# Two networks in one block, with the second network's weights prepared during the first

## The edit

Both networks' programs are put one behind the other in a single block, and the meeting of all engines between them is gone. The buffers of network two overlay those of network one, so the engines now wait on network one's semaphores where they take such a buffer over; TensorE also gives the first credits for network two's buffers itself. Weights 6 to 8 (first layer of network two) are loaded and split in the last iteration but one (one in each of steps 1, 2 and 3), weights 9 to 11 (second layer) in the last iteration (two in step 2, one in step 3). For this ScalarE's and GpSimd's loops are one iteration shorter and the iteration is written out. The last group's normalisation moves behind two copies of n_wh on ScalarE, its residual sum into VectorE's first step of network two, and the store of the last but one group's x1 into network two's program.

```diff
-SPLIT_WITH = {1: (6,), 2: (7, 8), 3: ()}
+
+
+SPLIT_EARLY = {1: (6,), 2: (7,), 3: (8,), 4: ()}
+SPLIT_LATE = {1: (), 2: (9, 10), 3: (11,)}
...
+        done = Done(w_hi_ready=w_hi_ready, w_lo_ready=w_lo_ready, x_loaded=x_loaded, adj_loaded=adj_loaded,
+                    hT_lo_ready=hT_lo_ready, max_done=max_done, proj_out=proj_out, ctx_done=ctx_done,
+                    proj_psum=proj_psum, o_ready=o_ready, res_o_ready=res_o_ready, scaled_ready=scaled_ready,
+                    x1_ready=x1_ready, res_loaded=res_loaded, c_shift_ready=c_shift_ready, c_shift=c_shift, c_rstd=c_rstd)
...
+        def weight_halves(i):
+            hi = (w_hi[0], w_hi[1], shared.next_hi, shared.second_hi)[i // 3]
+            lo = (w_lo[0], w_lo[1], shared.next_lo, shared.second_lo)[i // 3]
+            return hi[:, i % 3], lo[:, i % 3]
...
-                    sp.wait_ge(w_hi_ready, i - 5)
-                    sp.wait_ge(w_lo_ready, i - 5)
+                    before = i - 6 if i < 9 else i - 3
+                    sp.wait_ge(w_hi_ready, before + 1)
+                    sp.wait_ge(w_lo_ready, before + 1)
                 sp.dma_start(raw[i], weights[i]).then_inc(w_loaded[i], 16)
...
+            for i in range(6, 9):
+                load_weights(i)
             turn(last - 1, lambda s: load_x(0, s, x1_g))
-            for i in range(6, 9):
+            for i in range(9, 12):
...
-                out = w_hi[:, i] if i < 6 else shared.next_hi[:, i - 6]
-                act.activation(out.rearrange("p t n -> p (t n)"), raw[i], ACT.Copy
+                if i == 9:
+                    act.wait_ge(proj_psum, after(iters - 1, 1, 6, 6))
+                hi, _ = weight_halves(i)
+                act.activation(hi.rearrange("p t n -> p (t n)"), raw[i], ACT.Copy
                                ).then_inc(w_hi_ready, 1)
...
-            with act.Fori(0, iters - 1) as it:
+            with act.Fori(0, iters - 2) as it:
                 for k in (1, 2, 3, 4):
                     step(it, k)
+            for k in (1, 2, 3, 4):
+                step(iters - 2, k, split=SPLIT_EARLY[k])
             for k in (1, 2, 3):
-                step(iters - 1, k, final=True, split=SPLIT_WITH[k])
-            c_normalise(iters - 1, 3)
...
-                lo, hi = (w_lo[:, i], w_hi[:, i]) if i < 6 else (shared.next_lo[:, i - 6], shared.next_hi[:, i - 6])
+                if i == 9:
+                    pool.wait_ge(proj_psum, after(iters - 1, 1, 6, 6))
+                hi, lo = weight_halves(i)
...
+            pe.wait_ge(first.hT_lo_ready, after(iters - 1, 3, 1, 2))
+            pe.sem_inc(hT_hi_ready, 1)
+            pe.sem_inc(hT_lo_ready, 1)
+            pe.sem_inc(wh_hi_ready, 2)
+            pe.sem_inc(wh_lo_ready, 2)
+            pe.sem_inc(lin_out, 1)
+            pe.wait_ge(first.w_hi_ready, 9)
+            pe.wait_ge(first.w_lo_ready, 9)
+            pe.wait_ge(first.max_done, after(iters - 1, 3, G, G))
+            pe.wait_ge(adj_loaded[0], 16)
             transpose_adj(0).then_inc(oT_psum, 1)
+            pe.wait_ge(first.proj_out, after(iters - 1, 3, 6, 6 + 3))
             for ht in range(KT):
                 factor(0, 0, ht)
             linear(0, 0, 0)
...
             transpose_o(0, 1)
             scores(0, 0)
             pe.wait_ge(ones_ready, 4)
+            pe.wait_ge(first.ctx_done, after(iters - 1, 3, G, G))
             step(0, 0)
-            pe.wait_ge(w_hi_ready, 3)
-            pe.wait_ge(w_lo_ready, 3)
+            pe.wait_ge(first.w_hi_ready, 12)
+            pe.wait_ge(first.w_lo_ready, 12)
...
-            for i in range(3):
-                sp.dma_start(w_raw[:, i, :], weights[9 + i]).then_inc(w_loaded[i], 16)
             for s in range(STREAMS):
+                sp.wait_ge(first.x_loaded[s], 16 * (iters + 1))
                 sp.sem_inc(x_loaded[s], 16)
+                sp.wait_ge(first.adj_loaded[s], 16 * (iters + 1))
                 sp.sem_inc(adj_loaded[s], 16)
+            sp.wait_ge(first.x1_ready, after_group(iters - 1, 0, G, G))
+            sp.dma_start(x_g[x_g.shape[0] - 2], x_out[0][:]).then_inc(shared.x1_stored[0], 16)
             load_res(0, 0)
             sp.wait_ge(last_summed, G)
             load_res(0, 1)
...
+            def normalise_last():
+
+                act.wait_ge(first.c_shift_ready, after(iters - 1, 3, G, G))
+                for b in range(G):
+                    last = act.activation(ctx_o[1][:, b, :], ctx_o[1][:, b, :], ACT.Identity,
+                                          bias=first.c_shift[:, b:b + 1], scale=first.c_rstd[:, b:b + 1])
+                last.then_inc(first.res_o_ready, 1)
...
-            act.sem_inc(hT_hi_ready, 1)
-            act.sem_inc(wh_hi_ready, 2)
             copy_adjT(0, 0)
-            for ht in range(KT):
-                act.wait_ge(w_loaded[ht], 16)
-                act.activation(second_hi[:, ht].rearrange("p t n -> p (t n)"), w_raw[:, ht, :], ACT.Copy
-                               ).then_inc(w_hi_ready, 1)
-                factor_high(0, 0, ht)
+            factor_high(0, 0, 0)
+            factor_high(0, 0, 1)
+            normalise_last()
+            factor_high(0, 0, 2)
...
+            pool.wait_ge(first.res_o_ready, after_group(iters - 1, 1, 1, 1))
+            pool.wait_ge(shared.x1_stored[1], 16 * iters)
...
-            for i in range(3):
-                pool.wait_ge(w_hi_ready, i + 1)
-                pool.tensor_tensor(second_lo[:, i].rearrange("p t n -> p (t n)"), w_raw[:, i, :],
-                                   second_hi[:, i].rearrange("p t n -> p (t n)").bitcast(F32), ALU.subtract
-                                   ).then_inc(w_lo_ready, 1)
...
+            def last_residual():
+
+                dve.wait_ge(first.res_loaded[1], loads_until(iters - 1, 1))
+                for b in range(G):
+                    dve.wait_ge(last_shifted, b + 1)
+                    dve.scalar_tensor_tensor(out=x_out[1][:, b, :], in0=x_out[1][:, b, :], scalar=0.0,
+                                             in1=x_res[1][:, b, :], op0=ALU.max, op1=ALU.add
+                                             ).then_inc(last_summed, 1)
...
+                if opening:
+                    last_residual()
...
-            dve.sem_inc(hT_lo_ready, 1)
-            dve.sem_inc(wh_lo_ready, 2)
-            dve.sem_inc(lin_out, 1)
+            factor_low(0, 0, 0)
             make_sides(0, 0)
-            for ht in range(KT):
+            for ht in range(1, KT):
                 factor_low(0, 0, ht)
-            for b in range(G):
-                dve.wait_ge(last_shifted, b + 1)
-                dve.scalar_tensor_tensor(out=x_out[1][:, b, :], in0=x_out[1][:, b, :], scalar=0.0,
-                                         in1=x_res[1][:, b, :], op0=ALU.max, op1=ALU.add
-                                         ).then_inc(last_summed, 1)
             linear_bias(0, 0, 0)
-            step(0, 0)
+            step(0, 0, opening=True)
...
+        one = network_one(nc, ctx, shared, x, adj, weights, rows, columns, consts, x1)
+        two = network_two(nc, ctx, shared, one, x1, adj, weights, out)
+        block = ctx.enter_context(nc.Block())
...
+        @block.tensor
+        def _(pe):
+            one.tensor(pe)
+            two.tensor(pe)
+
+        @block.scalar
+        def _(act):
+            one.scalar(act)
+            two.scalar(act)
```

More of the change, by code:

```diff
@@ L1 @@
+from collections import namedtuple
 from contextlib import ExitStack
@@ L87, with __init__ @@
 PROJECTIONS = [(0, LEFT), (0, RIGHT), (1, LEFT), (1, RIGHT), (0, SELF), (1, SELF)]
+class Program:
+    def __init__(self, sync, tensor, scalar, gpsimd, vector, done=None):
+        self.sync, self.tensor, self.scalar, self.gpsimd, self.vector = sync, tensor, scalar, gpsimd, vector
+        self.done = done
+Done = namedtuple("Done", "w_hi_ready w_lo_ready x_loaded adj_loaded hT_lo_ready max_done proj_out ctx_done proj_psum "
+                          "o_ready res_o_ready scaled_ready x1_ready res_loaded c_shift_ready c_shift c_rstd")
 class Shared:
@@ L120, in __init__, with network_one @@
         self.x1_stored = [ctx.enter_context(nc.semaphore(f"x1_stored{s}")) for s in range(STREAMS)]
-def network_one(nc, shared, x, adj, weights, rows, columns, consts, x1):
+def network_one(nc, sems, shared, x, adj, weights, rows, columns, consts, x1):
     iters = x.shape[0] // (G * STREAMS)
@@ L141, in sem @@
         def sem(name):
-            return ctx.enter_context(nc.semaphore("n1_" + name))
+            return sems.enter_context(nc.semaphore("n1_" + name))
         w_raw = sb("w_raw", [P, 3, KT * D])
         raw = [w_raw[:, i, :] for i in range(3)] + [shared.w_raw2[:, i, :] for i in range(3)]
-        raw += raw[0:3]
-        w_hi = sb("w_hi", [P, LAYERS * 3, KT, D], F32R)
-        w_lo = sb("w_lo", [P, LAYERS * 3, KT, D], F32R)
+        raw += raw[0:3] + raw[0:3]
+        w_hi, w_lo = [], []
+        for layer in range(LAYERS):
+            w_hi.append(sb(f"w_hi{layer}", [P, 3, KT, D], F32R))
```

(86 more changed lines are left out.)

## The computation

```
h = relu(layernorm(x));  x = x + net_one(h, adj)
h = relu(layernorm(x));  x = x + net_two(h, adj)

net_one, per layer:
  a    = softmax(h h^T / sqrt(384)) * adj, divided by its row sum
  ctx  = (a * upper) (h Wl^T + bl) + diag(a) * (h Ws^T + bs) + (a * lower) (h Wr^T + br)
  h    = relu(layernorm(ctx) * g + b)
net_two, per layer:
  u    = h (h W_left^T)^T / sqrt(384) on and above the diagonal, h (h W_right^T)^T / sqrt(384) below it
  a    = exp(u) * adj, divided by its row sum
  ctx  = a (h W_lin^T + b_lin)
  h    = relu((ctx - mean) / (std + 0.001) * g + b)
```

## The kernel as it stood

| what | value |
| --- | --- |
| time, median of 3 runs | 1779.81 us (1779.34 to 1780.74) |
| time of the profiled execution | 1779.77 us |
| its span | 1778.0 us |
| TensorE (PE) busy | 1744.1 us, 98% |
| VectorE (DVE) busy | 1441.5 us, 81% |
| ScalarE (ACT) busy | 1034.7 us, 58% |
| GpSimd (POOL) busy | 733.1 us, 41% |
| granted TensorE clock, 880 to 890 us | 0.51 |
| granted TensorE clock, 890 to 900 us | 1.00 |
| n_wh_hi on ScalarE, mean of one | 590 ns |
| n_wh_lo on VectorE, mean of one | 692 ns |

### Profiler output for the unedited kernel

One profiled execution on the slowest core, in us unless ns is written; L12 is line 12 of the kernel. 1 busy time (PEld: TensorE's weight loads), 2 busy tenths in 40 slices (PEclk: granted clock), 3 DMA queues, 4 the chain that ended last, 5 costly groups with the idle time before them and its releaser, 6 DMA issues. The chain is left out here.

```text
span 1778.0 us, 37680 instructions
## 1 busy us (share of the span) xinstructions
PE 1744.1 (98%) x11840; PEld 1716.7 (97%) x11840; DVE 1441.5 (81%) x3939; ACT 1034.7 (58%) x2190; POOL 733.1 (41%) x927
## 2 busy tenths in 40 slices
PE   7999999999999999999899999999999999999996
PEld 7999999999999999999799999999999999999996
DVE  6888888888888888888778787778887888787876
ACT  5565555565555566555555656655566556656564
POOL 4655565655566555566722221122212122211222
PEclk9999999999999999999899999999999999999998
DMA  5110111111111111112111111111011110111110
GB/s 200 53 49 29 59 50 56 41 58 30 59 50 56 41 47 41 57 49 85 66 55 60 40 37 41 59 59 59 18 41 59 59 59 18 59 42 59 59 34 20
DMA packets 73400, 93.96 MB, mean 53 GB/s; under 512 B 4641, under 2 KB 71713, under 8 KB 73377
## 3 DMA queue, kind: packets, MB, share of 16 engines
q1 hardware_dynamic: 73376, 93.68, 16.6%
HBM read 68.49 MB, written 25.17 MB: 53 GB/s over the span
## 5 line engine op out<-in xcount | busy, mean ns | idle before, releaser
L1178 POOL TENSOR_TENSOR n_c_sigma<-n_c_var,n_half 128x2 f32<-128x2 f32 x64 | 44.5, 695 | 581.2 <-DVE n_c_var L1283 581.2
L528 POOL TENSOR_TENSOR n_proj_lo<-n_proj,n_proj_hi 128x384 fp32r<-128x384 f32 x256 | 260.4, 1019 | 56.1 <-ACT n_proj_hi L453 55.9
L67 PE MATMUL n_ps_w<-n_w_hi,hT_halves 128*128 128x384 f32 x1152 | 272.2, 344 | 1.1 <-ACT n_ident_r L513 1.1
L72 PE MATMUL n_ps_w<-n_w_hi,hT_halves 128*128 128x384 f32 x1152 | 263.5, 336 | 0.0
L77 PE MATMUL n_ps_w<-n_w_lo,hT_halves 128*128 128x384 f32 x1152 | 262.9, 335 | 0.0
L453 ACT ACTIVATE n_proj_hi<-n_proj 128x384 fp32r<-128x384 f32 x256 | 133.0, 520 | 167.3 <-DVE n_proj L709 166.2
L72 PEld LDWEIGHTS n_ps_w<-n_w_hi,hT_halves 128*128 128x128 f32 x1152 | 206.6, 188 | 0.0
L77 PEld LDWEIGHTS n_ps_w<-n_w_lo,hT_halves 128*128 128x128 f32 x1152 | 206.3, 188 | 0.0
L709 DVE TENSOR_TENSOR n_proj<-n_ps_w,row 128x384 f32<-128x384 f32 x256 | 142.0, 555 | 69.4 <-PE n_ps_w L77 63.1
L67 PEld LDWEIGHTS n_ps_w<-n_w_hi,hT_halves 128*128 128x128 f32 x1152 | 195.2, 190 | 1.4 <-ACT n_ident_r L513 1.4
L1114 ACT ACTIVATE n_wh_hi<-n_ps_wh 128x512 fp32r<-128x512 f32 x192 | 113.4, 590 | 92.9 <-PE n_ps_wh L998 90.7
(11 more groups left out here) (146 smaller groups left out, 4832.6 us busy)
## 6 DMA issues: line engine op xcount, KB each, us to landing
x_in<-x SPq DMA_DIRECT2D x64, 384.0 KB, 4.2
x_res<-x SPq DMA_DIRECT2D x64, 384.0 KB, 3.6
x<-x_out SPq DMA_DIRECT2D x32, 384.0 KB, 2.8
out<-x_out SPq DMA_DIRECT2D x32, 384.0 KB, 2.8
adj_in<-adj SPq DMA_DIRECT2D x64, 128.0 KB, 3.7
n_w_raw<-weights SPq DMA_DIRECT2D x9, 576.0 KB, 6.4
row<-rows SPq DMA_DIRECT2D x12, 192.0 KB, 8.6
w_raw<-weights SPq DMA_DIRECT2D x3, 576.0 KB, 9.0
```

The lines of the kernel that those rows point to most:

```text
L67: pe.matmul(out, a_hi, b_hi, start=(i == 0), stop=False)
L72: pe.matmul(out, a_lo, b_hi, start=False, stop=False)
L528: pool.tensor_tensor(proj_lo[:, b, m], proj[:, b, m], proj_hi[:, b, m].bitcast(F32), ALU.subtract).then_inc(proj_lo_ready, 1)
```

## A guess before measuring

The prediction took TensorE to bound the kernel, except at the border between the networks: 1779.8 less 7.9 us idle and 2.5 us slow clock, plus 1.5 us given back, makes 1770.9 us, range 1768.8 to 1773.8 us.

## Measured

New time over old: 0.9941, so faster.

The changed kernel took 1769.24 us, median of 6 runs (1768.97 to 1770.30), against 1779.78 us before (median of 6, 1779.34 to 1780.74): a ratio of 0.9941, 95% interval 0.9928 to 0.9953, or 10.5 us less. The profiled execution took 1770.30 us over a span of 1768.5 us; it is the slowest of the six.

The account below looks back on a forecast made before the run.

Parts of the forecast that it names:

- TensorE bounds the kernel except at the border, and the border holds 7.9 us of idle time and 2.5 us of slow clock: Between the networks: TensorE, busy 98% of the span, idles 7.9 us and loses 2.5 us to half clock; 10.4 us at stake.
- The slow pace is that of the clock after the idle time: Network two's start: nine groups of three matmuls take 0.64 us each at half clock against 0.36 afterwards, 2.5 us more.
- All that TensorE needs is ready when its context matmuls end: At the border: operands for the adjacency transposes and first n_ps_wh are ready about then, so the idle stretch nearly disappears.
- 1 us of waits at the third product, since VectorE and GpSimd are late: Third n_ps_wh product: its buffer is emptied at about 881 us, TensorE would start at 880.7 us; 1 us of waits estimated.
- 0.5 us for the splits in two iterations and for the late residual: Possible gaps from splits in two iterations, plus two VectorE operations in a step of network two: 0.5 us together given back.
- The sum: Whole kernel: 1779.8 less 7.9 idle and 2.5 slow clock, plus 1.5 given back, makes 1770.9 us.
- The strongest way to the other side: At the border: takeover waits chain TensorE as long as the meeting, clock falls again, added work costs 1 to 2 us; 1781 us.

## Afterwards

### Why the prediction held, and where its sum was off

The main cause of the 10.5 us is that TensorE no longer waits at the border between the networks. With the meeting of all engines put back and nothing else, the kernel took 1779.61 us, as the kernel before (1779.94 in the same comparison) and not as the changed one (1769.24).

- *TensorE bounds the kernel except at the border, and the border holds 7.9 us of idle time and 2.5 us of slow clock.* Right on both. The idle time fell from 7.88 to 0.27 us. The first nine groups of three matmuls behind it fell from 5.74 to 3.30 us, 2.44 us. The stretch from the last context matmul of network one to the first linear matmul behind network two's first scores is 10.33 us shorter by the two traces.
- *The slow pace is that of the clock after the idle time.* Right. The granted clock was 0.52, the 1.2 GHz level, in the first 7 us of network two before, after 7.9 us of idleness, and 1.00, the 2.4 GHz level, after the change. With the meeting put back and TensorE computing 39 unused matmuls in it, the groups went at 0.36 us instead of 0.64, with the same start of network two behind them. The Trainium skill says in "TensorE: Matmul & The Clock Gate", section "What's actually happening", that the throttled state is the default and that activity releases it; the traces agree (0.52 behind the idle stretch, 1.00 from 890 us on, with TensorE at work again). The medians of the two kernels with the meeting, with and without the unused matmuls, differ by only 0.95 us where the border in their traces differs by 2.2, so the clock's share of the total is shown by the traces and not by the medians.
- *All that TensorE needs is ready when its context matmuls end.* Right, but only because TensorE gives the first credits for network two's buffers itself. With one block, and these credits left to ScalarE and VectorE, TensorE waited 3.97 us for VectorE, lost the clock for eight groups of three matmuls (5.12 us instead of 2.94) and the kernel took 1774.95 us. The prediction did not price this part of the change by itself; it is half of the gain.
- *1 us of waits at the third product, since VectorE and GpSimd are late.* The term that was mis-sized: 0.25 us. The prediction's own two times, 881 us for the emptied buffer and 880.7 us for TensorE's wish to start, were 0.3 us apart, and the trace has just that: TensorE would have started at 881.53 us, VectorE emptied the buffer at 881.64, and TensorE started at 881.78. Rounding it up to 1 us had no row behind it. The start at the border cost another 0.27 us that was not counted. The reason given for VectorE's lateness, GpSimd's work on the last weights, is borne out: with no splits in network one's last iteration there is no wait at the third product. The 0.27 us stands in none of the three other traces in which TensorE crosses the border in a single block.
- *0.5 us for the splits in two iterations and for the late residual.* It did not appear against the kernel before. TensorE of the changed kernel keeps a constant distance of 0.92 us to that of before through the last two iterations of network one, its one gap in the last step is 0.65 us where it was 0.64, and the first step of network two has no new wait.
- *The sum.* About 0.6 us were given back at the border (0.27, and 0.32 with the wait at the third product), not 1.5. That is 0.9 of the 1.7 us by which the predicted 1770.9 us were too many. Another 0.8 us are small gains that the sum did not have: 0.40 at the transposes, 0.20 at the scores and 0.18 in the first step of network two.
- *The strongest way to the other side*, waits chained at the border for as long as the meeting lasted, did not come about. VectorE ended network one 4.4 us after TensorE and was needed 4.9 us after it, behind two products of 2.2 us each.

The prediction counted the early preparation of the second-layer weights only as a cost, and here the runs show more. By itself it brings nothing: with the meeting in place the kernel took 1779.61 us with it and 1779.94 without. Without the meeting it keeps 5.7 us of the gain: with the second-layer weights split at network two's start, as before the change, the kernel took 1774.97 us. The first step of network two then comes 11 us sooner than before (886.8 instead of 898.0 us) and runs beside GpSimd's three subtractions of 128x1152, 2.78 us each. VectorE operations with two operands in SBUF, 0.42 to 0.55 us otherwise, took 2.31, 2.98 and 2.82 us beside them, and TensorE waited 5.5 us behind them. With the subtractions cut into nine of 128x384 (1.1 us each) they took 0.65, 1.36 and 1.23 us, and the kernel 1770.72 us. So 4.3 of the 5.7 us come from the length of the single GpSimd operation and not from the amount of its work. The Trainium skill says in "SBUF — State Buffer", section "SBUF: two separate sides", that a VectorE operation with two inputs in SBUF and a GpSimd operation that reads SBUF share a port pair under "an **exclusive lock**, not a bandwidth split", held for a whole instruction by whoever starts first. The three operations agree with it: each ended 0.2 to 0.3 us behind the end of one of GpSimd's three equal parts, and the VectorE operation behind them that reads PSUM took its usual 0.55 us.

The early preparation has a price too. In both kernels without splits in network one's last iteration, TensorE needed 13.37 us from its last context matmuls' start to network two's first linear matmul behind the scores, where the changed kernel needed 15.10. So the changed kernel is 1.7 us slower there: about 1 us lies in the last context matmuls, where the kernel before had the same gap of 0.64 us from its own splits, and the rest at the border. With the splits in network two's first step, that step took 8.7 us more in three operations and 3.7 us more in nine.

What stays open: why the kernel with the 39 unused matmuls gains only 0.95 us in its median, and what makes the 0.27 us at the start of the border. Two things were not tried: splitting the second-layer weights ahead of network one's last iteration, which could save up to 1.7 us, and at network two's start letting GpSimd split them ahead of the last group's scaling.

### What to carry to other kernels

Where two phases of a kernel meet, ask when the bounding engine has what it needs itself, and let it go on with waits on just that; the first credits of a buffer should come from the engine that needs them, if its own waits already show that the buffer is free. Price the idle time and the slow clock behind it together: here they gave back 7.6 and 2.4 us. Work that was harmless behind a meeting can become critical when the meeting goes, so look at what the quicker phase will now run beside, and keep GpSimd operations short where VectorE is on the path.

### What the hardware showed that was not expected

An idle stretch of 4.0 us of TensorE cost nearly as much slow clock (2.2 us over eight groups) as one of 7.9 us (2.4 us over nine).

The clock also fell behind short gaps alone. In the kernel with the subtractions cut into nine, the timeline of PE in network two's first step is:

```profile
890.77 0.44 PE L71 MATMUL n_ps_ctx<-n_lin_hi,n_dT_hi 128*128 128x386 f32 x1 [0.65 <-ACT n_dT_hi L1182]
891.47 0.44 PE L76 MATMUL n_ps_ctx<-n_lin_hi,n_dT_lo 128*128 128x386 f32 x1 [0.26 <-DVE n_dT_lo L1408]
...
892.85 0.66 PE L76 MATMUL n_ps_ctx<-n_lin_hi,n_dT_lo 128*128 128x386 f32 x1 [0.58 <-DVE n_lin_lo L1383]
...
893.63 0.84 PE L71 MATMUL n_ps_wh<-hT_halves,next_hi 128*128 128x256 f32 x3
894.27 0.84 PE L76 MATMUL n_ps_wh<-hT_halves,next_lo 128*128 128x256 f32 x3
```

Its windows have the granted clock behind the busy times:

```profile
893.00:896.00 3.00, 3.00 (x14) 3.00 (x15) 1.94 (x6) 1.16 (x2) 3.00 (x4) 0.50 0.00 0
```

No gap is longer than 0.65 us, and yet the groups behind them go at 0.64 us each; the granted clock is 0.96 from 890 to 893 us, 0.50 from 893 to 896 and 0.97 from 896 to 899. TensorE was busy for 1.52 of the 3 us from 890 us on. A single gap of 0.65 us, as in the last step of network one, left the clock at 1.00, and so did one of 1.43 us behind the 39 unused matmuls.

GpSimd's nine operations took 9.92 us beside VectorE where the three took 8.33, so cutting them cost GpSimd 1.6 us.
